# A ninth embedding table kept on chip in a recommendation tower

**Profile.** One profiled execution on the slowest core, in us unless ns is written; L12 is line 12 of the kernel. 1 busy time (PEld: TensorE's weight loads), 2 busy tenths in 40 slices (PEclk: granted clock), 3 DMA queues, 4 the chain that ended last, 5 costly groups with the idle time before them and its releaser, 6 DMA issues.

```text
span 402.0 us, 8017 instructions
## 1 busy us (share of the span) xinstructions
PE 369.1 (92%) x2976; PEld 350.5 (87%) x2976; DVE 249.1 (62%) x715; ACT 235.4 (59%) x428; POOL 283.9 (71%) x297
## 2 busy tenths in 40 slices
PE   5998878878999899998999899998999899998797
PEld 3888768778999799998999799988999799988786
DVE  6896989546794586736675586836775476413141
ACT  3477645466655845666564845666565744568234
POOL 5777778777777777777777777777777777777010
PEclk9999999999999999999999999999999999999699
DMA  7991231223122322223122222223222221232010
GB/s 205 255 264 49 54 94 47 71 65 91 46 54 73 83 71 55 61 64 100 52 55 73 81 72 54 61 65 93 57 52 74 78 73 54 58 81 66 14 20 2
DMA packets 21488, 30.54 MB, mean 76 GB/s; under 512 B 6986, under 2 KB 15680, under 8 KB 21323
## 3 DMA queue, kind: packets, MB, share of 16 engines
q0 software_dynamic: 9312, 19.00, 18.1%
q1 hardware_dynamic: 11852, 10.83, 10.4%
q10 hardware_dynamic: 287, 0.21, 0.2%
HBM read 26.86 MB, written 0.01 MB: 67 GB/s over the span
## 4 chain that ended last, share of the span: by engine, by line
POOL 56%; PE 20%; issue 18%; DMA 3%; ACT 2%; DVE 0%; ACTq 0%
POOL rows L266 56%; PE ps_feat L316 4%; PE ps_gram L340 4%; DMA rows<-in_tbl,ids_now 3%; PE ps_mlp L349 2%; PE ps_feat L319 2%; PE ps_feat L321 2%; PE ps_feat L283 1%; PE ps_feat L293 1%; PE ps_mlp L356 1%; ACT feat L544 1%; DMA ids_few<-in_ids_kept 1%; PE ps_mlp L426 1%; PE ps_feat L379 0%; ACT feat L531 0%
## 5 line engine op out<-in xcount | busy, mean ns | idle before, releaser
L266 POOL DMA_INDIRECT rows<-in_tbl,ids_now x288 | 281.4, 977 | 89.3 <-issue 85.7
L766 DVE TENSOR_SCALAR hot<-ids_all,row_no 125x256 fp32r<-125x256 f32 x512 | 159.8, 383 | 17.9 <-PE ps_feat L321 11.0
L340 PE MATMUL ps_gram<-feat 128*123 128x108 f32 x1024 | 123.2, 276 | 2.6 <-ACT feat L531 1.4
L340 PEld LDWEIGHTS ps_gram<-feat 128*123 128x123 f32 x1024 | 118.4, 192 | 6.4 <-ACT z L517 2.6
L319 PE MATMUL ps_feat<-hot,table_hi 125*128 125x256 f32 x480 | 117.4, 286 | 1.8 <-ACT stage L547 0.9
L321 PE MATMUL ps_feat<-hot,table_lo 125*128 125x256 f32 x480 | 115.4, 282 | 0.0
L517 DVE COPY z<-ps_gram 27x208 f32<-27x208 f32 x128 | 46.9, 367 | 84.5 <-PE ps_gram L340 79.5
L319 PEld LDWEIGHTS ps_feat<-hot,table_hi 125*128 125x128 f32 x480 | 90.4, 188 | 3.0 <-ACT stage L547 1.4
L321 PEld LDWEIGHTS ps_feat<-hot,table_lo 125*128 125x128 f32 x480 | 90.4, 188 | 0.0
L531 ACT COPY feat<-ps_feat 128x512 f32<-128x512 f32 (+1 forms) x80 | 77.9, 979 | 8.3 <-PE ps_feat L283 7.2
L544 ACT COPY feat<-ps_feat 128x256 f32<-128x256 f32 x32 | 19.9, 622 | 82.4 <-PE ps_feat L321 77.4
(11 more groups left out here) (73 smaller groups left out, 299.9 us busy)
## 6 DMA issues: line engine op xcount, KB each, us to landing
rows<-in_tbl,ids_now POOLq DMA_INDIRECT x288, 2.5
table_lo_before<-in_tbl SPq DMA_DIRECT2D x8, 448.0 KB
dense<-in_dense_t SPq DMA_DIRECT2D x8, 128.0 KB
w_lo_before<-in_w SPq DMA_DIRECT2D x1, 1024.0 KB, 17.4
zp_lo_before<-in_dense_t SPq DMA_DIRECT2D x8, 128.0 KB, 2.5
zp_lo_before<-z SPq DMA_DIRECT2D x15, 39.0 KB
zp_lo_before<-z SPq DMA_DIRECT2D x15, 36.0 KB
w_lo_before<-in_w SPq DMA_DIRECT2D x1, 512.0 KB, 18.6
```

The source lines that it names most:

```text
L266: nc.gpsimd.indirect_dma_start(rows[:, row_at(t, f), :], None, gathered[f], bass.IndirectOffsetOnAxis(ap=ids_now[:, t, f:f + 1], axis=0),) ...
L340: mm = nc.tensor.matmul(ps_gram[at % 2][0:FOUR, c, 0:4 * F], four[:, 0:FOUR], four.rearrange("d (j f) -> d j f", f=FPAD)[:, :, 0:F], start ...
L766: op = nc.vector.tensor_scalar(hot[0:VROWS, u % HOTS, c, :], ids[0:VROWS, k, :], row_no[0:VROWS, no + UNIT * i + c:no + UNIT * i + c + 1], ...
```

**Old kernel.**

| | before |
|---|---|
| median of 3 runs | 402.4 us |
| profiled execution, its own time | 404.07 us |
| its span | 402.0 us |
| TensorE busy | 369.1 us (92%) |
| VectorE busy | 249.1 us (62%) |
| ScalarE busy | 235.4 us (59%) |
| GpSimd busy | 283.9 us (71%) |
| chain that ended last | GpSimd 56%, TensorE 20%, issue 18%, DMA 3% |

**Computes.**

```python
e = jnp.stack([tbl_0[ids[:, 0]], ..., tbl_25[ids[:, 25]]], axis=1)      # [2048, 26, 128]
combined = jnp.concatenate([e, r_dense_x[:, None, :]], axis=1)          # [2048, 27, 128]
interact = jnp.einsum('bfd,bgd->bfg', combined, combined)
z = interact[:, _TRIU_I, _TRIU_J]                                       # 351 products
h = jnp.concatenate([z, r_dense_x], axis=1)
h = jnp.maximum(h @ W_top1 + b_top1, 0.0)                               # 479 -> 512
h = jnp.maximum(h @ W_top2 + b_top2, 0.0)                               # 512 -> 256
y = h @ W_top3                                                          # 256 -> 1
```

**Modification.** A ninth table (one of those with 1250 rows, as 125 x 10) is kept, so 17 are gathered, 272 gathers instead of 288. The 17 are turned in groups of 4, 3, 4, 3 and 3 instead of 4, 4, 4, 4 and 2, and the ring has 10 rows instead of 14. A fifth `look_up` and a fifth `spread_ids`, of one table each, join the order of every half. To make room, the ids are turned into numbers in place (`ids_few` lies over `ids_few_no`), and `y` lies in `hid2`; ids are therefore loaded after the spreadings of the half before, in three DMAs.

```diff
-CHUNKS = [8] * 8
+CHUNKS = [8] * 8 + [10]
...
-GROUPS = [range(f, min(f + 4, GATHERED)) for f in range(0, GATHERED, 4)]
-TURNS = len(GROUPS)
-ROWS = 14
+GROUP_SIZES = (4, 3, 4, 3, 3)
+TURNS = len(GROUP_SIZES)
+GROUPS = [range(sum(GROUP_SIZES[:n]), sum(GROUP_SIZES[:n + 1])) for n in range(TURNS)]
+TURN_OF = [n for n, group in enumerate(GROUPS) for f in group]
+ROWS = 10
...
-    return 0 if x < 0 else TURNS * (x // GATHERED) + x % GATHERED // 4 + 1
+    return 0 if x < 0 else TURNS * (x // GATHERED) + TURN_OF[x % GATHERED] + 1
...
-        ids_few = sb("ids_few", [PAIRS, 2, HALF], I32)
-        ids_few_no = sb("ids_few_no", [P, 2, HALF], F32R)
+        at = (nc.sbuf_base + 31) // 32 * 32
+        ids_few_no = ctx.enter_context(nc.sbuf_tensor("ids_few_no", [P, 2, HALF], F32R, align_bytes=32))
+        ids_few = nc.alloc_sbuf_tensor_at("ids_few", [PAIRS, 2, HALF], I32, offset=at)
...
-        y = sb("y", [1, HALF])
+        y = hid2[0:1, 0, :]
...
             def load_ids(h):
                 if h > 0:
-                    sp.wait_ge(ids_few_ready, h)
-                sp.dma_start(ids_few[:], ids_kept[:, h * HALF:(h + 1) * HALF].rearrange("(p k) s -> p k s", k=2)
+                    sp.wait_ge(ids_spread, PAIRS * h)
+                else:
+                    sp.wait_ge(constants_set, 2)
+                at = slice(h * HALF, (h + 1) * HALF)
+                sp.dma_start(ids_few[0:PAIRS - 1, :, :], ids_kept[0:KEPT - 1, at].rearrange("(p k) s -> p k s", k=2)
                              ).then_inc(ids_few_landed, 16)
+                for k in range(2):
+                    sp.dma_start(ids_few[PAIRS - 1:PAIRS, k, :], ids_kept[KEPT - 1:KEPT, at]).then_inc(ids_few_landed, 16)
...
             def even(t):   # TensorE
...
                 turn(t, 2)
+                look_up(h, 3)
                 products(t - 1, 3)
                 spread_ids(h + 1, 1)
-                look_up(h, 3)
                 turn(t, 3)
+                look_up(h, 4)
                 layer2(h - 2, 0)
                 turn(t, 4)
                 layer2(h - 2, 1)
+                spread_ids(h + 1, 2)
...
             def odd(t):    # TensorE
...
-                spread_ids(h + 1, 2)
+                spread_ids(h + 1, 3)
...
-                spread_ids(h + 1, 3)
+                spread_ids(h + 1, 4)
```

More of the change, by code:

```diff
@@ L62, in feat_turns @@
 def feat_turns():
-    order = [("ids", 0, n) for n in range(PAIRS)]
+    order = [("ids", 0, n) for n in range(3)]
     for n in range(PAIRS):
-        order += [("pair", 0, n), ("tile", 0, n)]
-    order += [("tile", 0, PAIRS), ("ids", 1, 0), ("ids", 1, 1)]
+        order += [("pair", 0, n), ("tile", 0, n)] + [("ids", 0, n + 3)] * (n + 3 < PAIRS)
+    order += [("ids", 1, n) for n in range(3)]
     for t in range(1, TILES):
@@ L69, in feat_turns @@
         if t % 2 == 0:
-            order += [("tile", t, 0), ("pair", h, 2), ("tile", t, 1), ("ids", h + 1, 0), ("tile", t, 2),
-                      ("ids", h + 1, 1), ("pair", h, 3), ("tile", t, 3), ("tile", t, 4)]
+            order += [("tile", t, 0), ("pair", h, 2), ("tile", t, 1), ("ids", h + 1, 0), ("tile", t, 2), ("pair", h, 3),
+                      ("ids", h + 1, 1), ("tile", t, 3), ("pair", h, 4), ("tile", t, 4), ("ids", h + 1, 2)]
         elif h + 1 < HALVES:
-            order += [("tile", t, 0), ("tile", t, 1), ("ids", h + 1, 2), ("tile", t, 2), ("pair", h + 1, 0),
-                      ("tile", t, 3), ("ids", h + 1, 3), ("pair", h + 1, 1), ("tile", t, 4)]
+            order += [("tile", t, 0), ("tile", t, 1), ("ids", h + 1, 3), ("tile", t, 2), ("pair", h + 1, 0),
+                      ("tile", t, 3), ("ids", h + 1, 4), ("pair", h + 1, 1), ("tile", t, 4)]
         else:
@@ L235, in _ @@
             load_dense(0)
-            load_ids(1)
             sp.dma_start(w1_sb[:], w1).then_inc(weights_landed, 16)
@@ L241, in _ @@
             sp.dma_start(b2_sb[:], b2).then_inc(biases_landed, 16)
+            load_ids(1)
             load_dense(1)
@@ L292, in spread_ids @@
                 bank_free(at)
-                nc.tensor.matmul(ps_feat[at % 2][:], ident_r[:, p:p + 1].broadcast_to([P, P]),
-                                 ids_few_no[:].rearrange("p k s -> p (k s)"), start=True, stop=True).then_inc(ids_spread, 1)
+                n = len(PAIR[p])
+                nc.tensor.matmul(ps_feat[at % 2][:, 0:HALF * n], ident_r[:, p:p + 1].broadcast_to([P, P]),
+                                 ids_few_no[:, 0:n, :].rearrange("p k s -> p (k s)"), start=True, stop=True
+                                 ).then_inc(ids_spread, 1)
             def look_up(h, p):
@@ L485, in _ @@
             pe.wait_ge(ident_ready, 2)
-            for p in range(PAIRS):
+            for p in range(3):
                 spread_ids(0, p)
@@ L490, in _ @@
                 turn(0, n)
-            turn(0, PAIRS)
-            spread_ids(1, 0)
-            spread_ids(1, 1)
+                if n + 3 < PAIRS:
+                    spread_ids(0, n + 3)
+            for p in range(3):
+                spread_ids(1, p)
             odd(1)
@@ L551, in number_ids @@
                     return
[L552 to L557, removed]
+                act.wait_ge(ids_few_landed, 16 * 3 * (h + 1))
                 copy(ids_few_no[0:PAIRS, :, :], ids_few[:]).then_inc(ids_few_ready, 1)
@@ L567, in empty_ids @@
                     act.wait_ge(hot_built, units_before(old // PAIRS, PAIR[old % PAIRS].stop))
-                copy(ids_all[:, no % IDS, :, :].rearrange("p k s -> p (k s)"), ps_feat[at % 2][:]).then_inc(emptied, 1)
+                n = len(PAIR[p])
+                copy(ids_all[:, no % IDS, 0:n, :].rearrange("p k s -> p (k s)"), ps_feat[at % 2][:, 0:HALF * n]
+                     ).then_inc(emptied, 1)
             def unstage(t):
@@ L614, in result2 @@
                 act.wait_ge(mlp_done, at + 1)
+                if n == 0 and h > 0:
+                    act.wait_ge(y_written, 16 * h)
                 nc.scalar.activation(hid2[:, n, :], mlp_bank(at)[:, 0:HALF], ACT.Relu,
@@ L622, in store_y @@
                 act.wait_ge(mlp_done, at + 1)
-                if h > 0:
-                    act.wait_ge(y_written, 16 * h)
-                copy(y[:], mlp_bank(at)[0:1, 0:HALF]).then_inc(mlp_copied, 1)
+                copy(y, mlp_bank(at)[0:1, 0:HALF]).then_inc(mlp_copied, 1)
                 act.wait_ge(mlp_copied, at + 1)
-                act.dma_start(out[h * HALF:(h + 1) * HALF, :].rearrange("b o -> o b"), y[:]).then_inc(y_written, 16)
+                act.dma_start(out[h * HALF:(h + 1) * HALF, :].rearrange("b o -> o b"), y).then_inc(y_written, 16)
             def even(t):
@@ L639, in even @@
                 empty_turn(t, 2)
+                empty_pair(h, 3)
                 take(t - 1, 3)
                 empty_ids(h + 1, 1)
-                empty_pair(h, 3)
                 empty_turn(t, 3)
+                empty_pair(h, 4)
                 result2(h - 2, 0)
@@ L646, in even @@
                 result2(h - 2, 1)
+                empty_ids(h + 1, 2)
             def odd(t):
@@ L656, in odd @@
                 empty_turn(t, 1)
-                empty_ids(h + 1, 2)
+                empty_ids(h + 1, 3)
                 take(t - 1, 3)
@@ L664, in odd @@
                 empty_turn(t, 3)
-                empty_ids(h + 1, 3)
+                empty_ids(h + 1, 4)
                 result1(h - 1, 2)
@@ L701, in _ @@
             empty_turn(0, 0)
+            empty_ids(0, 3)
             for n in (4, 5, 6):
@@ L705, in _ @@
             empty_turn(0, 1)
-            for n in (7, 0, 1):
-                split_table(n)
+            empty_ids(0, 4)
+            split_table(7)
+            split_table(8)
             empty_pair(0, 2)
@@ L710, in _ @@
             number_ids(1)
-            for n in (2, 3):
-                split_table(n)
+            split_table(0)
+            split_table(1)
             empty_pair(0, 3)
             empty_turn(0, 3)
+            split_table(2)
+            split_table(3)
+            empty_pair(0, 4)
             empty_turn(0, 4)
-            empty_ids(1, 0)
-            empty_ids(1, 1)
+            for p in range(3):
+                empty_ids(1, p)
             odd(1)
@@ L801, in even @@
                 put_dense(t)
+                build(h, 4)
                 take(t - 1, 3)
@@ L846, in _ @@
             build(0, 1)
+            split_table(4)
+            split_table(5)
             build(0, 2)
-            for n in range(WHOLE_FIRST, KEPT):
-                split_table(n)
+            split_table(6)
+            split_table(7)
+            split_table(8)
+            build(0, 3)
             put_dense(0)
-            build(0, 3)
+            build(0, 4)
             split_table(0)
             split_table(1)
+            build(1, 0)
             take(0, 0)
             split_table(2)
+            split_table(3)
             take(0, 1)
-            build(1, 0)
-            split_table(3)
             take(0, 2)
@@ L881, in _ @@
                 dve.wait_ge(mlp_done, at + 1)
```

(2 more changed lines are left out.)

**Effect.** The kernel now needs 3.9% more time.

With the change the kernel takes 419.68 us (median of 10 runs, 418.42 to 420.72) against 404.44 us before (10 runs); the ratio is 1.039, 95% interval 1.036 to 1.042.

The account below looks back on a forecast made before the run. The prediction took TensorE to replace GpSimd as the bound, 46.4 against 42.6 us per two tiles; 387.5 us of TensorE busy time plus 16.5 us idle gave 404 us, range 397 to 412.

Parts of the forecast that it names:

- the work: On TensorE: 160 more matmuls 0.12 us apart, 19 us, take its busy time from 369.1 to about 387.5 us.
- the bound changes hands: Per two tiles TensorE needs 46.4 us against 42.6 us of GpSimd, so TensorE replaces GpSimd as the bound.
- the idle time: TensorE's 33 us of idle time shrinks to 16.5 us, as what the gathers caused, mostly 50 to 100 us, should close.
- the start: TensorE up to 50 us: about 4 us of idle time at the start and 4 us of bank changes stay.
- new waits: On TensorE: some added idle time, because ten rows of room allow less running ahead and ids load later.
- The last gather: On GpSimd: 16 gathers fewer at 1.28 us, 20.5 us, so GpSimd would be done near 351 us.
- The fast way out: Ten rows suffice and TensorE's idle time shrinks to 4 + 4 + 3 us: about 397 us; faster by over 1%, 0.20.
- The slow one: The small buffer stalls the gathers 1 to 2 us in every pair of tiles: 412 us; slower by over 1%, 0.35.

**Why the prediction was wrong.**

The prediction was 404 us (397 to 412), no difference worth the name; measured are 419.7 us, 4% slower.

**The main cause.** The ninth table hands the pace to TensorE, and two things that came with it make TensorE wait: the new order of spreading, turn and look-up on two banks, and the ring of ten rows. With the spreadings moved apart and 14 rows of room, all else as in the change, the kernel took 406.7 us instead of 419.7: of a loss of 15.2 us 3.7 us are left (against the kernel before beside each, 404.4 and 403.0 us). The order alone was worth 6.9 us, the ring alone 2.4 us (5.6 and 1.1 us by the same comparison); the rest came only when both were mended. In the profiled run with the order alone mended about 3.3 us, an estimate, went to a lower granted clock after two waits for rows, which the larger ring takes away.

**Right: the work.** Matmuls 0.12 us apart, 160 more of them, were to take TensorE's busy time from 369.1 to 387.5 us; it is 386.1 us. A part of this nearness is luck: in the profiled run of the kernel before, the last 64 products took 10.23 us, partly at a granted clock of 0.50, against 7.13 us after, so 3.1 us of the 369.1 us were clock and not work, and the change added about 20 us, an estimate, where 18.4 were forecast. A pair of tiles was to need 46.4 us of TensorE; with the waits taken out it took 46.4 and, with the larger ring, 46.2 us, against 45.7 us before (put at 45.2 us). That the bound changes hands is shown from both sides: leaving out three quarters of the ninth table's matmuls, 1.8 us in a pair, shortened the pair by 1.7 us, while GpSimd's waiting for turns, 38.8 us, cost nothing in the steady part: with 14 rows in the ring and nothing else changed TensorE had no wait for rows there either, and the pair stayed at 47.9 us.

**Wrong: the idle time.** The step that failed is that TensorE's idle time would shrink from 33 to 16.5 us because the gathers caused most of it: 11 us were to stay at the start, at bank changes up to 50 us and at the end, and 5.5 us were left for new waits, put down to the smaller ring and the later ids. It is 30.6 us.

- From 110 to 350 us the waits for rows did go, 7.2 us before and none after, and were replaced by 7.3 us of waits for ScalarE to empty the bank of a spreading, two in every pair of tiles. The new places in the order were not in the prediction's account of new waits. On the engine that is the bound they came back nearly in full: 1.5 us of them in a pair, and the pair went from 47.8 to 46.4 us with the spreadings moved apart. The Trainium skill (PSUM — Partial Sum Buffer, Engine vs sequencer instructions) says that matmuls start and complete in program order; the trace agrees: during the 0.68 us at 172 us no matmul behind the look-up started.
- From 50 to 100 us the idle time was to close and stayed, 8.6 against 9.5 us. The ring of ten stopped the gathers twice early on, 5.6 us before the one at 17.5 us and 4.1 us before the one at 45.4 us, and the rows came late. With 14 rows that stretch was idle for 4.5 us. The prediction had the ring among the new waits and, as a danger, in every pair, but not here; in the steady pairs it cost nothing.
- The last gather was to start near 351 us and did at 388.6 us. That was no fault in itself: GpSimd was waiting for TensorE.

Two slips in the sums are small beside this. 387.5 and 16.5 us add up to a span, and the time of an execution is about 2 us longer (404.07 us for a span of 402.0). With the 4, 4 and 3 us of idle time that were to stay in the best case, the sum is 398.5 us and not the 397 us given.

**Wrong: the start.** The prediction left the waits up to 50 us as they were, about 8 us, and added only work, of which the ninth look-up is 2.4 us (20 matmuls 0.12 us apart). The first products came 7.0 us later. The trace shows the ids 1.0 us later, a first look-up of 9.31 instead of 8.38 us, more uses of the two banks between look-ups, with waits of 0.3 to 0.6 us for ScalarE, and the ninth look-up behind the rest; with the ids in their own buffer the first products came 0.6 us earlier. The other parts of the start were read from the trace and not tried. Leaving out three quarters of the ninth table's matmuls brought nothing there: by ScalarE's timeline its splitting of tables held the banks.

**The rival ways.** The fast way out, 397 us with the small ring sufficing, did not come. The slow one, 412 us by gathers that stall in every pair, pointed the right way, was still 7.7 us short, and was wrong in its mechanism: from 110 to 350 us TensorE waited for no rows. Even with the spreadings apart and 14 rows the kernel is 0.95% slower than before (interval 0.65 to 1.26%): in the profiled runs the pair of tiles is 0.5 us longer and the start 7.7 us, while the stretch up to tile 3 and the end are 4.5 and 3.9 us shorter, 3.1 us of the latter by the clock of the last products. So the trade of 16 gathers for 160 matmuls and a longer start buys nothing here, but by itself it loses little.

**What to carry to other kernels.**

When work moves from the engine that sets the pace to one that is 92% busy, the second can become the bound, as here, and the waits in its order then count nearly in full; price the order anew, above all where three users of a pair of banks follow each other with only a short one between. Look for what the idle time of the new bound consists of, stretch by stretch, before counting it as free. A ring that is large enough for the steady part can still be too small for the start, where the turns that free it come late.

**What the runs showed of the hardware.**

In the run with only the spreadings moved apart, two waits of TensorE of 2.07 and 2.05 us were followed by a granted clock of 0.50, its lower level of 1.2 GHz, and matmuls of a look-up started 0.21 us apart instead of 0.12 for some 3 us. In the run of the change itself a wait of 2.12 us, ended at 54.6 us, was not followed by it; the granted clock stayed at 1.00. In the profiled run of the kernel before, waits of 1.89 and 0.68 us close to each other, ended at 374.9 us, were followed by a granted clock of 0.50 from 376 to 380 us, and 64 products took 10.23 us instead of 7.13. So waits of this length can cost more than themselves, but do not always.
